# The head of an eight-core graph-attention kernel: the first chunk's K projections ahead of the transposed targets and the Q projections

## What was changed

The head's order turns round. The loads begin with the weights of K and the transposed sources of the first chunk; gain, bias and the row of `bk` follow them, then the sources in rows, the targets, and the weights of V and Q. TensorE spreads gain and bias as before, then makes all four K projections of the first chunk (with the sums for K between them and their rank products after them), the transposed targets, the sums for V, and the four Q projections. VectorE, ScalarE and GpSimd follow that order, and the preparation of the second chunk's sources moves from the first period into the head. The first period's fill loses three K projections, and is spread out: the pairs of units at 4, 6, 8 and 10 have one half of a pair of projections each, where those at 4, 8 and 10 had two halves and the one at 6 had none. The transposed targets share two PSUM banks with K, and a third among themselves. What the diff below leaves out renames indices of the weights, counts a semaphore for the halves, and moves two waits to names of the new order.

```diff
-    for q in range(QT):
-        put(("TQ", q), 2 + q)
-    for m in range(PAIRS - 1):
+    for m in range(PAIRS):
+        put(("K", 0, m), m)
+    for q, b in enumerate((5, 2, 3, 5)):
+        put(("TQ", q), b)
+    for m in range(PAIRS):
         put(("Q", m), m % 2)
-    put(("Q", PAIRS - 1), 1)
-    put(("K", 0, 0), 0)
-    first = ((("V", 0, 0), ("V", 0, 1)), (("K", 0, 1), ("V", 0, 2)), (("K", 0, 2), ("V", 0, 3)), (),
-             (("K", 0, 3), ("V", 1, 0)), (("K", 1, 0), ("V", 1, 1)), (("K", 1, 1), ("V", 1, 2)), (("K", 1, 2), ("V", 1, 3)))
-    for pair, both in enumerate(first):
-        if both:
-            fill[2 * pair] = (both, (0, 1))
+    fill[0] = ((("V", 0, 0), ("V", 0, 1)), (0, 1))
+    fill[2] = ((("V", 0, 2), ("V", 0, 3)), (0, 1))
+    for u, i in ((4, 0), (8, 1)):
+        both = (("K", 1, i), ("V", 1, i))
+        fill[u], fill[u + 2] = (both, (0,)), (both, (1,))
+    fill[12] = ((("K", 1, 2), ("V", 1, 2)), (0, 1))
+    fill[14] = ((("V", 1, 3),), (0, 1))
...
-    rank_ps = [acc_ps[:, 1], acc_ps[:, 2]]
+    rank_ps = [acc_ps[:, 2]] * 2
...
-    w_lo_by = {("Q", 0): ("pool", 1), ("Q", 1): ("dve", 1), ("K", 0): ("pool", 2), ("K", 1): ("dve", 2),
-               ("V", 0): ("pool", 3), ("V", 1): ("dve", 3)}
+    w_lo_by = {("K", 0): ("dve", 1), ("K", 1): ("dve", 2), ("V", 0): ("pool", 1), ("V", 1): ("pool", 2),
+               ("Q", 0): ("pool", 3), ("Q", 1): ("dve", 3)}
...
-    apart = [u for u in fill if u < UNITS and u % QT > 0]
-    first_both = place[fill[0][0][0]]
+    apart = [2]
...
-            return {0: [(1, 0), (1, 1)], 2: [(1, 2), (1, 3)], 10: [(2, 0), (2, 1)], 12: [(2, 2), (2, 3)]}.get(at, [])
+            return {10: [(2, 0), (2, 1)], 12: [(2, 2), (2, 3)]}.get(at, [])
...
-            return {0: [(1, 2), (1, 3)], 4: [(2, 0)], 5: [(2, 1)], 7: [(2, 2)], 8: [(2, 3)]}.get(at, [])
+            return {4: [(2, 0)], 5: [(2, 1)], 7: [(2, 2)], 8: [(2, 3)]}.get(at, [])
...
         ht_rows = io["h_target"].rearrange("(q p) d -> q p d", p=P)
-        sp.dma_start(ht[:, 0], ht_rows[0]).then_inc(ht_w12_in[0], 16)
+        sp.dma_start(mem["cols"][:], io["cols"]).then_inc(cols_in, 16)
+        load_w("K", 0)
+        load_xt(0, 0)
+        load_xt(0, 1)
+        load_w("K", 1)
+        load_xt(0, 2)
+        load_xt(0, 3)
         for i, name in enumerate(("ln1_scale", "ln1_bias")):
             sp.dma_start(mem["rows"][0:1, i], io[name].unsqueeze(0)).then_inc(ln1_in, 16)
-        for q in range(1, QT):
+        sp.dma_start(bk_row, io["bk_row"]).then_inc(ln1_in, 16)
+        sp.dma_start(x_first, io["x"][0:CH].rearrange("(q p) d -> p q d", p=P)).then_inc(whole_x_in, 16)
+        for q in range(QT):
             sp.dma_start(ht[:, q], ht_rows[q]).then_inc(ht_w12_in[q], 16)
-        sp.dma_start(mem["cols"][:], io["cols"]).then_inc(cols_in, 16)
-        load_w(0)
-        sp.dma_start(x_first, io["x"][0:CH].rearrange("(q p) d -> p q d", p=P)).then_inc(whole_x_in, 16)
-        for k in range(KT):
-            load_xt(0, k)
-        load_w(1)
-        sp.wait_ge(ident_ok, 7)
-        sp.dma_start(bk_row, io["bk_row"]).then_inc(cols_in, 16)
-        load_adj(0, 0)
-        load_w(2)
+        for kind in "VQ":
+            for half in range(2):
+                load_w(kind, half)
         load_x(1, 0)
         load_x(1, 1)
-        sp.dma_start(mem["nm_i"][:], io["nodemask"]).then_inc(mask_in, 16)
-        load_adj(0, 1)
         for k in range(KT):
             load_xt(1, k)
+        load_adj(0, 0)
+        sp.dma_start(mem["nm_i"][:], io["nodemask"]).then_inc(mask_in, 16)
         load_x(1, 2)
         load_x(1, 3)
-        load_adj(1, 0)
+        load_adj(0, 1)
         load_x(2, 0)
         load_x(2, 1)
         columns_to_rows(1)
+        load_adj(1, 0)
...
         pool.wait_ge(cols_in, 16)
         columns = rank_cols.rearrange("p (k n) -> p k n", k=KT)
         for at in (0, 32):
             pool.tensor_copy(columns[:, :, at:at + 2], scale_col.unsqueeze(2).broadcast_to([P, KT, 2])).then_inc(rank_cols_ok, 1)
             pool.tensor_copy(columns[:, :, at + 2:at + 4], bias_col.unsqueeze(2).broadcast_to([P, KT, 2])).then_inc(rank_cols_ok, 1)
-        pool.wait_ge(z_ok, QT)
+        pool.wait_ge(pad_ok, 1)
         pool.memset(rank_raw, 0.0).then_inc(ident_ok, 1)
         pool.memset(mem["rows"][:, 1], 0.0).then_inc(ident_ok, 1)
         for zeros in (slice(1, 2), slice(32, 33), slice(34, HD)):
             pool.memset(ones[:, zeros], 0.0).then_inc(ident_ok, 1)
         inverse_std_of_x(0)
-        weights_lo(pool, "K", 0)
+        for q in range(QT):
+            inverse_std(0, q)
         weights_lo(pool, "V", 0)
+        weights_lo(pool, "V", 1)
+        weights_lo(pool, "Q", 0)
...
-        take(("TQ", 0))
-        weights_hi("Q", 0)
-        take(("TQ", 1))
-        weights_hi("Q", 1)
-        take(("TQ", 2))
-        take(("TQ", 3))
+        for half in range(2):
+            weights_hi("K", half)
+            x_hi(0, 2 * half)
+            x_hi(0, 2 * half + 1)
         rank_cols_hi()
-        x_hi(0, 0)
-        x_hi(0, 1)
-        take(("Q", 0))
-        x_hi(0, 2)
-        x_hi(0, 3)
         scale_of_x(0)
         first_cols_hi()
+        weights_hi("V", 0)
+        rank_hi_rows(0)
+        weights_hi("V", 1)
+        weights_hi("Q", 0)
+        weights_hi("Q", 1)
+        first_rank_rows()
+        for m in range(PAIRS):
+            take(("K", 0, m))
+        for q in range(QT):
+            take(("TQ", q))
+        x_hi(1, 0)
+        x_hi(1, 1)
+        rank_hi_rows(1)
+        x_hi(1, 2)
+        x_hi(1, 3)
+        adj_sizes(0, 0)
+        take(("Q", 0))
+        edges(0, 0)
+        scale_of_x(1)
         take(("Q", 1))
-        weights_hi("K", 0)
-        weights_hi("K", 1)
-        first_rank_rows()
+        cols_hi(1)
+        adj_sizes(0, 1)
         take(("Q", 2))
-        adj_sizes(0, 0)
-        edges(0, 0)
+        edges(0, 1)
         take(("Q", 3))
-        weights_hi("V", 0)
-        weights_hi("V", 1)
-        rank_hi_rows(0)
-        take(("K", 0, 0))
-        adj_sizes(0, 1)
-        edges(0, 1)
-        rank_hi_rows(1)
...
+        for half in range(2):
+            weights_lo(dve, "K", half)
+            x_lo(0, 2 * half)
+            x_lo(0, 2 * half + 1)
+        rank_cols_lo()
         for q in range(QT):
-            moments(0, q)
-            if q == 0:
-                dve.wait_ge(pad_ok, 1)
-            less_mean(0, q, scale1)
+            moments_of_x(0, q)
+        var_of_x(0)
+        moments(0, 0)
+        moments(0, 1)
+        std_of_x(0)
+        dve.wait_ge(pad_ok, 1)
+        less_mean(0, 0, scale1)
+        first_cols_lo()
+        for q in range(QT):
+            if q > 1:
+                moments(0, q)
             if q > 0:
-                times_rstd(0, q - 1, bias1)
+                less_mean(0, q, scale1)
+            if q > 1:
+                times_rstd(0, q - 2, bias1)
+            if q == 2:
+                rank_lo_rows(0)
+        times_rstd(0, QT - 2, bias1)
         times_rstd(0, QT - 1, bias1)
+        for m in range(PAIRS):
+            take(("K", 0, m))
         for q in range(QT):
             take(("TQ", q))
             if q == 1:
                 weights_lo(dve, "Q", 1)
-        for q in range(QT):
-            moments_of_x(0, q)
-        var_of_x(0)
-        rank_cols_lo()
+        moments_of_x(1, 0)
+        moments_of_x(1, 1)
+        rank_lo_rows(1)
+        for k in range(KT):
+            x_lo(1, k)
+        moments_of_x(1, 2)
+        moments_of_x(1, 3)
+        var_of_x(1)
         take(("Q", 0))
-        for k in range(KT):
-            x_lo(0, k)
-            if k == 0:
-                std_of_x(0)
-        first_cols_lo()
+        dve.wait_ge(mask_in, 16)
+        dve.tensor_scalar(nm[:], mem["nm_i"][:], 1, None, ALU.not_equal).then_inc(guard_ok, 1)
+        std_of_x(1)
         take(("Q", 1))
-        weights_lo(dve, "K", 1)
+        cols_lo(1)
         take(("Q", 2))
         take(("Q", 3))
-        dve.wait_ge(mask_in, 16)
-        dve.tensor_scalar(nm[:], mem["nm_i"][:], 1, None, ALU.not_equal).then_inc(guard_ok, 1)
-        weights_lo(dve, "V", 1)
-        rank_lo_rows(0)
-        moments_of_x(1, 0)
-        take(("K", 0, 0))
-        moments_of_x(1, 1)
         for u, (p, m, j) in enumerate(units):
             at = u % UNITS
             if (p, j) == (0, 0):
                 first_shift(u)
-            if u == 0:
-                rank_lo_rows(1)
...
             result = free_bank(task)
-            wait_operands(task)
+            first_k = task == ("K", 0, 0)
+            if not first_k:
+                wait_operands(task)
             for k in range(KT):
+                if first_k:
+                    by, count = w_lo_by["K", k // 2]
+                    pe.wait_ge(w_lo_ok[by], count)
+                    pe.wait_ge(x_lo_ok, k + 1)
                 for i, (a, b) in enumerate(((0, 0), (1, 0), (0, 1))):
                     x, y = product(task, slice(0, P), k, a, b)
```

(56 more changed lines are left out.)

## The computation

```python
hs = layer_norm(x, ln1_scale, ln1_bias)            # 4096 sources, D = 512
ht = layer_norm(h_target, ln1_scale, ln1_bias)     # 4096 targets
q = (ht @ Wq + bq).reshape(T, H, HD) / sqrt(HD)    # H = 8 heads, HD = 64
k = (hs @ Wk + bk).reshape(S, H, HD)
v = (hs @ Wv + bv).reshape(S, H, HD)
logits = where(adj != 0, einsum('thd,shd->hts', q, k), -1e30)
ctx = einsum('hts,shd->thd', softmax(logits), v).reshape(T, D)
ht = layer_norm(ht + ctx @ Wo + bo, ln2_scale, ln2_bias)
out = _layernorm(x + ht + gelu(ht @ W1) @ W2)
```

## Where the time went without the edit

| | |
|---|---|
| time, median of 3 runs | 580.71 us (579.35 to 580.74) |
| the profiled execution | 579.65 us, its slowest core's span 577.8 us |
| spans of the 8 cores in it | 575.8 to 577.8 us |
| TensorE busy | 544.4 us (94% of the span) |
| VectorE busy | 460.2 us (80%) |
| ScalarE busy | 314.4 us (54%) |
| GpSimd busy | 71.5 us (12%) |
| granted TensorE clock, mean of a core | 0.994 to 0.995 of full speed |

### Its profile

How to read it: one execution, slowest core, us unless ns; L and a number is a source line. 1 busy time by engine, 2 the same in 40 slices (tenths; PEclk the granted TensorE clock), 3 DMA queues, 4 the chain that set the end, 5 groups by cost and what they waited for, 6 DMA issues and landing times.

```text
span 577.8 us, 9274 instructions; the slowest of 8 cores (575.8 to 577.8 us)
## 1 busy us (share of the span) xinstructions
PE 544.4 (94%) x3511; PEld 358.2 (62%) x3511; DVE 460.2 (80%) x560; ACT 314.4 (54%) x393; POOL 71.5 (12%) x61
## 2 busy tenths in 40 slices
PE   4798989999999999999999999999999897999995
PEld 1566646666666655666665566666543377888883
DVE  5876788689999988998998899889959896544436
ACT  1475445666655665665665566566569733243340
POOL 2430001001001000100100010000000123343432
PEclk9999999999999999999999999999999998999999
DMA  8943163332133231231323111310044208000002
GB/s 218 289 124 101 2 157 84 51 99 93 4 92 88 43 92 39 92 56 40 97 33 92 40 37 3 110 37 2 2 151 141 72 3 291 2 1 0 2 2 77
DMA packets 35791, 42.70 MB, mean 74 GB/s; under 512 B 17347, under 2 KB 17347, under 8 KB 35738
## 3 DMA queue, kind: packets, MB, share of 16 engines
q1 hardware_dynamic: 35738, 42.01, 26.8%
HBM read 40.72 MB, written 1.11 MB: 72 GB/s over the span
## 4 chain that ended last, share of the span: by engine, by line
PE 76%; DVE 16%; issue 5%; ACT 2%; DMA 0%; POOLq 0%; SPq 0%; POOL 0%; DVEq 0%; ACTq 0%
PE f_w_ps L2322 26%; PE f_acc_ps L2415 15%; PE f_s_ps L2403 12%; PE f_acc_ps L2531 8%; DVE f_sums L2057 4%; PE f_acc_ps L2541 4%; PE f_w_ps L2311 3%; PE f_s_ps L2541 3%; DVE f_prob_late L2038 2%; DVE f_prob L2038 2%; PE f_w_ps L2302 1%; PE f_acc_ps L2370 1%; DVE f_stats L1924 1%; ACT f_prob L1864 1%; DVE f_x_stats L1954 1%
## 5 line engine op out<-in xcount | busy, mean ns | idle before, releaser
L2322 PE MATMUL f_w_ps<-f_wkv,f_zt 64*128 64x512 f32 x768 | 190.3, 391 | 0.0
L2322 PE MATMUL f_w_ps<-f_zt,f_wkv 64*128 64x512 f32 x720 | 184.3, 391 | 2.3
L2322 PEld LDWEIGHTS f_w_ps<-f_zt,f_wkv 64*128 64x128 f32 x720 | 130.5, 184 | 26.2 <-PE f_w_ps L2322 12.3
L2322 PEld LDWEIGHTS f_w_ps<-f_wkv,f_zt 64*128 64x128 f32 x768 | 134.8, 184 | 15.1
L2403 PE MATMUL f_s_ps<-f_q,f_kst 64*128 64x512 f32 x726 | 107.9, 401 | 4.5 <-ACT f_prob_late L1864 1.9
L1864 ACT ACTIVATE f_prob_late<-f_s_ps,f_top,f_x_scale 128x1024 f32<-128x1024 f32 x60 | 72.4, 1207 | 70.4 <-PE f_s_ps L2403 51.8
L1864 ACT ACTIVATE f_prob<-f_s_ps,f_top,f_x_scale 128x1024 f32<-128x1024 f32 x61 | 73.7, 1207 | 67.6 <-PE f_s_ps L2403 58.2
L2403 PEld LDWEIGHTS f_s_ps<-f_q,f_kst 64*128 64x128 f32 x726 | 65.2, 184 | 48.3 <-issue 23.9
L2038 DVE TENSOR_TENSOR f_prob<-f_prob,f_edge 128x1024 f32<-128x1024 f32 x60 | 73.1, 1218 | 20.0 <-ACT f_prob L1864 19.8
L2038 DVE TENSOR_TENSOR f_prob_late<-f_prob_late,f_edge 128x1024 f32<-128x1024 f32 x60 | 73.3, 1221 | 13.1 <-ACT f_prob_late L1864 13.0
L2057 DVE TENSOR_TENSOR f_sums<-f_sums,f_prob 128x1024 f32<-128x1024 f32 x60 | 73.4, 1223 | 2.6 <-ACT f_prob L1864 0.7
(11 more groups left out here) (145 smaller groups left out, 576.4 us busy)
## 6 DMA issues: line engine op xcount, KB each, us to landing
f_xt<-in_xt SPq DMA_DIRECT2D x32, 256.0 KB, 4.6
f_adj<-in_adj_t SPq DMA_DIRECT2D x16, 512.0 KB, 4.6
f_w_raw<-in_w SPq DMA_DIRECT2D x4, 2048.0 KB, 13.7
f_z<-in_x SPq DMA_DIRECT2D x28, 256.0 KB, 2.8
f_ht<-in_h_target SPq DMA_DIRECT2D x4, 256.0 KB, 5.3
f_sums<-in_Wq SPq DMA_DIRECT2D x2, 512.0 KB, 7.9
f_v<-in_x SPq DMA_DIRECT2D x1, 1024.0 KB, 11.3
f_sums<-in_Wk SPq DMA_DIRECT2D x2, 512.0 KB, 13.7
```

What stands on the lines that cost most here:

```text
L2322: last = pe.matmul(task_bank(task), x, y, start=((part, k, i) == (0, 0, 0)), stop=False)
```

## A guess before measuring

TensorE, busy 69.4 of 70 us at full clock past the first period, was taken as the bound. The head's 1.2 us and the first period's about 0.9 us lost made 2 us lost: 582.5 us, range 578.0 to 586.5.

## Measured

Change in run time: +6.0%.

The changed kernel took 615.09 us, median of 4 (608.95 to 617.22), against 580.59 us before: 6% slower, ratio 1.060 with an interval of 1.058 to 1.063. The profiled execution took 617.05 us, its slowest core's span 615.2 us.

A forecast was written before the change was run, and what follows sets the result against it.

The forecast's parts named there:

- What the head and the first period gain or lose reaches the end nearly whole: Past the first period: TensorE is busy 69.4 of 70 us, so earlier gains or losses reach the end nearly whole.
- At full clock: Past the first period: TensorE's busy 69.4 of 70 us were taken to run at full clock.
- gaps of 1.7 us at two units: First period: exponential ends 4.8 us after its scores, half a projection pair covers 3.1 us; 3.4 us over two head pairs.
- waits of 1.5 to 2 us in the head: Head: 2 us for transposes whose banks VectorE must empty, 1.5 us for the third Q projection.
- The rows of gain, bias and `bk` land at 10.5 us: Head: rows queue behind 2 MB, 7.3 us at 289 GB/s; landing at 10.5 us, spreading ends at 14.2 us.
- Some 40 us of work and waits from there to the first scores: Head, after spreading: projections, sums, rank products, transposes and waits, so first scores at 54.5 us, 1.2 us lost.
- The eight projections, put at 24 us: Head: eight projections on TensorE after the spreading of gain and bias take 24 us.
- The half pairs of projections leave 1.7 us idle at two units: First period: half pairs leave 3.4 us uncovered at two head pairs; the period loses about 0.9 us.
- the waits of 1.39 and 1.41 us: First period: these two waits of the kernel before should go, since the fill is more even.
- The strongest way to the other side: Head: rows land early, VectorE keeps up, first scores at 50 us, whole 577.5 us; chance of faster 0.27.

## Review

### Why the prediction was wrong

The forecast was 582.5 us, a loss of 2 us; measured were 615.09 us, a loss of 34.5 us. The direction was right, the size was not.

The main cause is TensorE's clock, which the forecast kept at full speed: some 25 of the 34.5 us. Three parts add up, by the mean end of the cores.

- The new order by itself, at full clock, costs about 10 us. With its idle gaps filled by matmuls that nothing reads, TensorE's clock stayed at 1.00 in the trace, and in the two executions of four without any stretch at 0.81 the cores ended at 586.7 us, for 577.1 us before; the whole took 589.2 and 589.4 us.
- The falls to half clock behind the new gaps cost about 6 us: cores of the changed kernel that had no stretch at 0.81 ended at 592.4 us.
- The stretch of some 160 us at a granted clock of 0.81, which 12 of 16 pairs of cores had, makes up the other 19 us. On the slowest core the work from the start of the second period to the middle of the fourth took 143.6 us instead of 124.7.

Point by point:

- *What the head and the first period gain or lose reaches the end nearly whole, as TensorE is busy all the time afterwards.* Right as far as the engine's being busy goes: from the middle of the fourth period (unit 56) to the last group of scores the slowest core keeps a distance of 37.5 us to its start in the kernel before.
- *At full clock.* This is the step that failed. It was read from the kernel before, where the clock stood at 1.00 with TensorE hardly ever idle, and was carried over to a kernel with new gaps. The forecast itself named gaps of 1.7 us at two units and waits of 1.5 to 2 us in the head, and priced each at its own length. The trace shows 1.86, 1.97, 1.40 and 1.91 us there, and behind each a stretch at 0.50 of the clock, 1.2 GHz. That waits bring the fall is shown by adding them to the kernel before: behind three waits of 3.2 us the clock fell in 23 of 24 cases (three waits on eight cores). The Trainium skill, page "TensorE: Matmul & The Clock Gate", section "HAM oscillation — how this bites in real kernels", describes this pattern, with waits of 3 to 5 us between bursts of matmuls that send the clock back to half rate. The traces agree with it on the added waits of 3.2 us; that 1.4 to 2.0 us were enough here is a difference, and the measurement decides.
- *The rows of gain, bias and `bk` land at 10.5 us, behind 2 MB at 289 GB/s.* A term of the sum that was mis-sized: on the slowest core the last of them landed at 15.39 us. By then 212 GB/s times 15.4 us, 3.3 MB, had been moved, so part of the larger loads queued behind these rows had been served along with the 2 MB. Loading the rows first brought the first scores 5.1 us forward on the mean and the time from 615.1 to 609.5 us. On two cores TensorE started at 10.6 and 10.8 us, as forecast, and still their scores began at 57.5 and 57.8 us, not at 54.5.
- *Some 40 us of work and waits from there to the first scores, at 54.5 us.* Near, but partly by luck: from the end of the spreading (19.28 us) to the first scores (62.19 us) were 42.9 us, of which the two falls in the head cost about 3.3 us. The eight projections, put at 24 us, took 27.3: the first two, TensorE's first dense work, 8.56 us where the next two took 5.75, and the last two 7.36 us where the two before them took 5.63.
- *The half pairs of projections leave 1.7 us idle at two units, the period loses about 0.9 us.* The two gaps were near right (1.86 and 1.97 us), the sum wasn't: the period took 75.1 us, 9.4 us more than 74.3 less the three projections. At full clock, with the gaps filled, it took 70.8 us, so about 4 us of this is clock and the other 5 us stand against the 0.9. The forecast had taken the waits of 1.39 and 1.41 us off; three others came in their place, 1.09 us before the first fill and 0.93 and 0.69 us before two of the transposed maxima. With the same two pairs left whole, the first period took 70.5 us on cores at full clock.
- *The strongest way to the other side, first scores at 50 us and 577.5 us in all,* did not come near: no core began its scores before 57 us in the trace of the changed kernel.

What is shown and what isn't: that the clock was lost, and what it cost, is shown by the traces and by the run with the gaps filled. The 0.81 stretch is not this kernel's alone, since the kernel before had it on 2 of 28 pairs of cores on one chip and on a pair in most executions on another. That it comes within 10 us of a rise of the clock from 1.2 to 2.4 GHz is shown by its place (on 41 of the 42 cores that had it in a trace): it began at 90 to 111 us with the gaps of the head filled, and at 49 to 50 us with those of the first period filled. That the gaps make it more frequent is likely but not proven: with all gaps filled it still came on 5 of 16 pairs for 12 of 16, and with waits added to the old kernel on only 4 of 24. Why the changed kernel has it more often than the old one stays open.

Even without any change of the clock the new order would have lost, those 10 us: about half because the first scores start late, for which the late rows alone were worth some 5 us (measured with the gaps open), and about half because the first period is shorter by only 3.5 us instead of 8.6.

### What to carry to other kernels

When an edit opens gaps on a TensorE that was hardly ever idle, price each gap with a stretch at half clock behind it, and look in the trace whether a gap of the kernel so far already has one behind it on some of the cores. Small rows that the first instruction needs belong at the very front of the load queue, ahead of the megabytes. On eight cores, compare kernels by the clock of each core first: a difference of 3% may be a stretch at a lower clock rather than the work moved.

### What the runs showed of the hardware

A stretch at a granted clock of 0.81, short falls to 0.50 within it counted in, lasted 159 to 162 us on each of the 40 cores that had one in the traces of the changed and tried kernels, always on both cores of a pair; the kernel before had one of 6.9 us on a pair in its trace. On 37 of these 42 cores it began 4.3 to 9.5 us after a return from 1.2 to 2.4 GHz in the middle of work, on four some 6 us after the first rise of the clock, and on one only with its partner. Many returns had none behind them. It ended without any change in the load: in the changed kernel TensorE was busy 156.39 of 158 us at 0.81 and 103.26 of the next 104 us at 1.00. It can last longer: in an execution of 671.63 us the mean clock of all eight cores was 0.82 to 0.83.

The Trainium skill, "TensorE: Matmul & The Clock Gate", section "Seeing it yourself", tells of a peak-current limit that takes a whole die to 13/16 of the clock once three of its cores run dense matmuls, and holds while the load lasts. The level agrees with the 0.81 here. The rest differs, and the measurement decides: with whole pairs of projections at units 4 and 8, cores 0 and 1 of a die ended at 584.0 and 585.4 us at a mean clock of 0.991 beside cores 2 and 3 at 606.1 and 607.0 us and 0.941 and 0.939; the stretch ended under full load; and all eight cores of the kernel before ran dense matmuls for 400 us at 1.00.

The length of a gap alone doesn't tell whether the clock falls. One of 1.40 us before the second transpose in the head had a fall at it on all eight cores of the changed kernel; those of 1.39 and 1.41 us in the first period of the kernel before had none on any core; and the wait of some 1.7 us before the scores of unit 2 had one on three cores before and on two after.
